# Attention units kept in one partition half and packed from SBUF, with another order of work in the opening

### What does this kernel compute?

```python
# x: (16, 256, 256) fp32; 16 heads of 16; 8 experts, top 1, hidden 512
xn = layernorm(x)
q, k, v = xn @ Wq + bq, xn @ Wk + bk, xn @ Wv + bv       # split into 16 heads
att = softmax(einsum('bnhd,bmhd->bnmh', q, k) / 4, axis=2)
s = einsum('bnmh,bmhd->bnhd', att, v) + xn
logits = xn @ router_w.T                                # top expert, sigmoid score
routed = sum_e down_e(up_e(xr_e) * silu(gate_e(xr_e)))  # xr_e = xn * score, 0 elsewhere
shared = (silu(xn @ sg) * (xn @ su)) @ sd
out = x + s * silu(routed + shared)
```

### What does the change do?

- A unit now lies in one partition half: slots 0 and 1 of the ring in the lower, 2 and 3 in the upper, all eight heads in the columns, which are twice as many. Units w and w + 2, whose matmuls are interleaved, lie in opposite halves. Maxima go to QP by two DMAs, not four.
- `qk_d` is gone: six DMAs copy q and k parts from `stag` in SBUF into `QP` and `KP`. `stag` is free for unit w + 2 when the packing of unit w has landed.
- SyncE stores the sums of a pair at the start of odd steps, not at the end of even ones. `OTs` has two buffers.
- In the opening, ScalarE normalises, with a scale and a bias, where VectorE did; the first two batches are transposed from SBUF, not read back from `xn_d`. Units 0 and 1 are spread between the logits, and the routing's later parts run in steps 0 and 1.

The diff, cut; sizes, semaphore counts and head numbering that follow from the above are left out:

```diff
+        def place(t, s, r0, r1):
+
+            base = HALF * (s // 2)
+            return t[s % 2][base + r0:base + r1, :]
...
-            def store_qk(i, w):
...
-                sp.wait_ge(qk_hi, count(i, w, 1, 1))
-                sp.wait_ge(qk_lo, count(i, w, 1, 1))
-                sp.dma_start(qk_d[bass.ds(count(i, w), 1), :, :, :, :].rearrange("u a l p t -> p (u a l) t"),
-                             stag[:, w % 2, :, :, :].rearrange("p a l t -> p (a l) t").bitcast(F32)).then_inc(qk_out[s], 16)
...
+                used, made = count(i, w, 8, -8 * (RING - 1)), count(i, w, 1, 1)
...
                 wait(sp, st_ready, used)
-                sp.wait_ge(qk_out[s], stored)
-
...
-                for half in range(2):
-                    sp.dma_start(place(QP, half, 0, 2 * DH), part(0, 0, 2, half)).then_inc(packed[s], 16)
-                    sp.dma_start(place(QP, half, 2 * DH, 3 * DH), part(0, 0, 1, half)).then_inc(packed[s], 16)
-                    sp.dma_start(place(KP, half, 0, DH), part(1, 0, 1, half)).then_inc(packed[s], 16)
-                    sp.dma_start(place(KP, half, DH, 3 * DH), part(1, 0, 2, half)).then_inc(packed[s], 16)
+                sp.wait_ge(qk_hi, made)
+                sp.wait_ge(qk_lo, made)
+                for t, a, parts in ((QP, 0, (0, 1, 0)), (KP, 1, (0, 0, 1))):
+                    for n, l in enumerate(parts):
+                        sp.dma_start(place(t, s, n * DH, (n + 1) * DH).bitcast(F32).rearrange("d (h t) -> d h t", t=N),
+                                     stag[:, w % 2, a, l, :].bitcast(F32)).then_inc(packed[s], 16)
...
-                for half in range(2):
-                    for l in range(2):
-                        row = HALF * half + MROW + l
-                        sp.dma_start(QP[s][row:row + 1, :].bitcast(F32).rearrange("o (r q) -> o r q", q=P),
-                                     mm[8 * half:8 * half + 8, l, :].bitcast(F32)).then_inc(m_in[s], 16)
+                for l in range(2):
+                    sp.dma_start(place(QP, s, MROW + l, MROW + l + 1).bitcast(F32).rearrange("o (r q) -> o r q", q=P),
+                                 mm[:, l, :].bitcast(F32)).then_inc(m_in[s], 16)
...
             store_xn(0)
+            sp.wait_ge(pads_set, RING // 2)
+            pack(0, 0)
             for hf in range(2):
                 sp.wait_ge(xn_out[hf], 16)
-            for b in range(2):
-                rows(b, b, xst, xst_in)
+            rows(2, 0, xst, xst_in)
             store_xn(1)
-            sp.wait_ge(xt_ready, 1)
-            rows(2, 0, xst, xst_in)
+            pack(0, 1)
             store_xn(2)
-            sp.wait_ge(pads_set, RING)
-            store_qk(0, 0)
-            pack(0, 0)
-            store_qk(0, 1)
-            store_xn(3)
-            pack(0, 1)
-            store_qk(0, 2)
             pack(0, 2)
             max_rows(0, 0)
-            store_qk(0, 3)
-            store_qk(0, 4)
+            store_xn(3)
             for hf in range(2):
...
             def step(i, w):
                 m, b = w % 2, i * 2 + w // 2
-                first = isinstance(i, int) and RING * i + w == 0
+                if m == 1 and not (isinstance(i, int) and RING * i + w == 1):
+                    sp.wait_ge(normed, count(i, w, 1, -1))
+                    store_s(b - 1)
                 if exists(i, w, 3):
                     pack(i, w + 3)
-                if not first and exists(i, w, AHEAD - 1):
-                    store_qk(i, w + AHEAD - 1)
                 if exists(i, w, 1):
                     max_rows(i, w + 1)
...
-                if m == 0 and not first:
-                    sp.wait_ge(normed, count(i, w, 1, 0))
-                    store_s(b - 1)
...
                 if not (isinstance(i, int) and RING * i + w < 2):
                     s, use = slot_use(i, w - 2)
-                    act.wait_ge(qk_out[s], use * 16)
+                    act.wait_ge(packed[s], use * 96)
...
+            def normalise(c):
+
+                act.wait_ge(moments_done, c + 1)
+                for j in range(GT):
+                    t = c * GT + j
+                    if c == 2 and j == 0:
+                        act.wait_ge(xt_ready, 2)
+                    if c >= 2:
+                        act.wait_ge(tr_ready, (c - 2) * GT + j + 1)
+                        if j % (GT // 2) == 0:
+                            act.wait_ge(xn_out[2 * j // GT], (c - 1) * 16)
+                    a_.activation(xnr[:, c % 2, j, :], x_all[:, t, :], ACT.Identity, bias=shift[:, t:t + 1],
+                                  scale=rstd[:, t:t + 1]).then_inc(xn_ready, 1)
+
             roots(0)
-            copy_t(0)
+            normalise(0)
             roots(1)
-            copy_t(1)
-            roots(2)
             xt_copy(0, 0)
+            xt_copy(1, 1)
             act.wait_ge(const_in, 16 * 6)
             hi_parts(0, 0)
-            xt_copy(1, 1)
+            roots(2)
+            normalise(1)
+            hi_parts(0, 1)
+            roots(3)
+            copy_t(0)
+            normalise(2)
+            hi_parts(0, 2)
+            max_hi(0, 0)
+            copy_t(1)
+            hi_parts(0, 3)
+            normalise(3)
+            xt_copy(2, 0)
             copy_t(2)
-            roots(3)
-            hi_parts(0, 1)
+            hi_parts(0, 4)
             copy_t(3)
-            hi_parts(0, 2)
             act.wait_ge(neg_max, 1)
             a_.activation(score[:, :], tmp[:, :], ACT.Exp, scale=-1.0).then_inc(exp_max, 1)
-            max_hi(0, 0)
-            hi_parts(0, 3)
-            xt_copy(2, 0)
-            hi_parts(0, 4)
...
             def o_copy(i, w, gr):
                 act.wait_ge(pv_done, count(i, w, 2, gr + 1))
-                wait(act, ot_ready, count(i, w, 1, 0))
-                a_.activation(OTs[:, gr, :], ps[:, PV, gr * N:(gr + 1) * N], ACT.Copy).then_inc(o_copied, 1)
+                wait(act, ot_ready, count(i, w, 1, -1))
+                a_.activation(OTs[:, w % 2, gr, :], ps[:, PV, gr * N:(gr + 1) * N], ACT.Copy).then_inc(o_copied, 1)
...
-            def normalise(c):
-                for j in range(GT):
...
-                    v.tensor_scalar(xnr[:, j, :], x_all[:, t, :], mv[:, t, 0:1], rstd[:, t:t + 1],
-                                    ALU.subtract, ALU.mult).then_inc(xn_ready, 1)
+                v.scalar_tensor_tensor(shift[:, some], mv[:, some, 0], -1.0, rstd[:, some], ALU.mult, ALU.mult)\
+                 .then_inc(moments_done, 1)
...
-            for c in range(3):
-                moments(c)
-                if c == 2:
-                    xt_rest(0, 0)
-                normalise(c)
-                if c > 0:
-                    take_logits(2 * c - 2)
-                    take_logits(2 * c - 1)
+            moments(0)
+            moments(1)
+            xt_rest(0, 0)
+            xt_rest(1, 1)
             dve.wait_ge(const_in, 16 * 6)
             lo_parts(0, 0)
-            xt_rest(1, 1)
+            moments(2)
+            lo_parts(0, 1)
             moments(3)
...
             take_logits(6)
             take_logits(7)
-            lo_parts(0, 2)
             route_top1()
-            dve.wait_ge(pads_set, RING + 1)
-            v_copy(1, 0, 0)
-            for c in range(SC):
-                if c == SC // 2:
-                    v_copy(2, 0, 1)
-                reduce_chunk(0, 0, c)
-            max_lo(0, 0)
-            route_counts()
-            lo_parts(0, 3)
-            xt_rest(2, 0)
-            route_slots()
-            route_rows()
-            lo_parts(0, 4)
             for c in range(SC):
                 reduce_chunk(0, 1, c)
-            route_tables()
+            route_counts()
...
+                ahead(0)
                 if not first and exists(i, w, AHEAD - 1):
                     lo_parts(i, w + AHEAD - 1)
                 if exists(i, w, 1):
                     max_lo(i, w + 1)
-                ahead(0)
...
+                if first:
+                    route_slots()
...
+                if first:
+                    route_rows()
+                if isinstance(i, int) and RING * i + w == 1:
+                    route_tables()
...
                 wait(pe, s_reduced, count(i, w, SC, (-1, 0, -2)[c] if c < 3 else c - 2))
...
+                    col = (2 * hp + h) * N
+                    return mmul(SA[c % 3][:, h, :], q[:, col + j * P:col + (j + 1) * P], k[:, col:col + N],
+                                start=True, stop=True, tile_position=(HALF * (s // 2), 0))
...
+            def xt_early(b):
+
+                pe.wait_ge(xn_ready, 2 * b + 2)
+                wait(pe, xt_lo, b)
+                for j in range(2):
+                    for k in range(KD):
+                        ins = transpose(ps[:, TRN, k * N + j * P:k * N + (j + 1) * P],
+                                        xnr[:, 0, 2 * b + j, k * P:(k + 1) * P])
+                ins.then_inc(xt_ready, 1)
+
...
+            xt_early(0)
+            xt_early(1)
             pe.wait_ge(w3_split, 1)
-            pe.wait_ge(xt_lo, 1)
```

(172 more changed lines are left out.)

28 lines of the change are left out of this document (8 added, 20 removed).

### What does the profiler show before the change?

The page is one execution under the profiler, slowest core; times in us unless marked ns, Lnnn a source line. Parts: engine busy times, 40 slices in busy tenths (PEclk is TensorE's granted clock), DMA queues, the critical chain, the costliest instruction groups (busy, mean ns, idle before and its releaser), DMA issues.

```text
span 773.1 us, 17968 instructions
## 1 busy us (share of the span) xinstructions
PE 671.0 (87%) x5438; PEld 544.2 (70%) x5439; DVE 431.7 (56%) x933; ACT 332.4 (43%) x693; POOL 295.3 (38%) x330
## 2 busy tenths in 40 slices
PE   1777699797988898989889999999999889889985
PEld 0546466565666665666448888888888888889984
DVE  6756878676687777787513444444444434334342
ACT  1342267565666666666643223333332323333331
POOL 6000155333333334320000647469000466656666
PEclk9675599899899999999859999999999999999998
DMA  9472586867677877776015433332111333334442
GB/s 282 149 227 76 140 225 201 208 173 203 181 200 190 210 191 212 191 200 175 17 34 165 135 132 133 115 132 78 54 54 35 116 123 128 115 110 132 126 137 82
DMA packets 85330, 111.91 MB, mean 145 GB/s; under 512 B 10960, under 2 KB 73296, under 8 KB 85296
## 3 DMA queue, kind: packets, MB, share of 16 engines
q1 hardware_dynamic: 78304, 89.57, 40.8%
q0 software_dynamic: 6992, 21.90, 9.0%
HBM read 71.31 MB, written 39.58 MB: 143 GB/s over the span
## 4 chain that ended last, share of the span: by engine, by line
PE 50%; SPq 13%; DMA 11%; issue 8%; DVE 8%; POOL 6%; ACT 3%; POOLq 0%; DVEq 0%; ACTq 0%
PE ps L1409 21%; PE ps L1156 7%; DMA QP<-mm 5%; PE ps L1250 4%; PE ps L1274 4%; PE ps L1436 4%; SPq L382 3%; DMA qk_d<-stag 3%; PE ps L1203 2%; PE ps L1500 2%; PE ps L1210 2%; DVE mx L986 2%; SPq L373 2%; SPq L371 2%; SPq L370 2%
## 5 line engine op out<-in xcount | busy, mean ns | idle before, releaser
L986 DVE TENSOR_REDUCE mx<-ps 128x2 f32<-128x512 f32 x256 | 163.1, 679 | 16.1 <-PE ps L1226 15.4
L1250 PE MATMUL ps<-QP,KP 50*128 50x256 f32 x512 | 106.9, 329 | 32.3 <-DMA QP<-mm 20.8
L1250 PEld LDWEIGHTS ps<-QP,KP 50*128 50x128 f32 x512 | 74.6, 201 | 69.5 <-issue 40.5
L1226 PE MATMUL ps<-KP,QP 48*128 48x256 f32 x512 | 105.9, 328 | 2.8 <-DVE mx L986 2.6
L1409 PE MATMUL ps<-WHI,xTf 128*128 x312 | 101.0, 406 | 0.6 <-ACT xTf L774 0.6
L1436 PE MATMUL ps<-xT,SHI 128*128 128x256 f32 x512 | 88.4, 285 | 0.9 <-ACT xT L795 0.8
L736 ACT ACTIVATE late<-ps 128x512 f32<-128x512 f32 x128 | 72.5, 591 | 29.4 <-PE ps L1250 29.0
L1226 PEld LDWEIGHTS ps<-KP,QP 48*128 48x128 f32 x512 | 73.8, 199 | 4.7 <-DVE mx L986 3.8
L1436 PEld LDWEIGHTS ps<-xT,SHI 128*128 128x128 f32 x512 | 73.7, 194 | 1.3 <-issue 1.0
L736 ACT ACTIVATE PT<-ps 128x512 f32<-128x512 f32 x128 | 69.7, 596 | 10.9 <-PE ps L1250 10.4
L1094 DVE TENSOR_TENSOR hTs<-ps,hTs 128x512 fp32r<-128x512 f32 x39 | 27.0, 692 | 79.8 <-ACT hTs L786 79.8
(11 more groups left out here) (164 smaller groups left out, 1368.5 us busy)
## 6 DMA issues: line engine op xcount, KB each, us to landing
qk_d<-stag SPq DMA_DIRECT2D x32, 512.0 KB, 3.7
QP<-qk_d SPq DMA_DIRECT2D x64, 128.0 KB
KP<-qk_d SPq DMA_DIRECT2D x64, 128.0 KB
WRAW<-in_wgu POOLq DMA_DIRECT2D x16, 512.0 KB, 5.1
xin<-xs_d SPq DMA_DIRECT2D x39, 128.0 KB, 2.1
ys_d<-yb SPq DMA_DIRECT2D x39, 128.0 KB, 1.7
x_all<-in_x SPq DMA_DIRECT2D x4, 1024.0 KB, 9.7
xn_d<-xnr SPq DMA_DIRECT2D x8, 512.0 KB, 3.0
```

Of the source, the lines that this page charges most:

```text
L986: v.reduce_max(mx[:, w % 2, at_h:at_h + 2, j], SA[c % 3], AX.X).then_inc(s_reduced, 1)
L1226: return mmul(SA[c % 3][:, h, :], QP[s][rows, col + j * P:col + (j + 1) * P], KP[s][rows, col:col + N], start=True, stop=True, tile_positi ...
L1250: return mmul(ps[:, ST + c % 2, h * N:(h + 1) * N], KP[s][rows, col + kt * P:col + (kt + 1) * P], QP[s][rows, col:col + N], start=True, st ...
```

### How long did it take before?

| what | us |
|---|---|
| median of 3 runs | 772.63 |
| the profiled execution's own time | 774.72 |
| its span | 773.1 |
| TensorE busy (share of the span) | 671.0 (87%) |
| VectorE busy | 431.7 (56%) |
| ScalarE busy | 332.4 (43%) |
| GpSimd busy | 295.3 (38%) |
| first product of q and k begins at | 35.76 |

### What did the forecast say?

Attention units, mostly TensorE matmul work, were taken to set the time from about 95 to 398 us, so only waits could go. 772.6 us less 18 (units) and 8 (opening) gave about 747 us, range 734 to 763.

### Faster or slower?

The edit cost 1.5% of the run time.

The changed kernel takes 781.86 us (777.7 to 788.08, 4 runs), the kernel before 772.59 us beside it: a ratio of 1.0154 with a 95% interval of 1.0104 to 1.0204. It is slower. Executions of one kernel differ by up to 3% (25 later ones of the kernel before ran from 756.7 to 780.8 us). A ratio leaves out executions that ran slow at a lower granted clock, so it can differ from that of the medians; the time stamps of the traces are therefore read beside the totals.

A forecast was written before the change was run, and what follows sets the result against it.

The forecast's parts named there:

- normalising goes to ScalarE, the first two batches skip the trip through DRAM, so the first q and k come near 20 us: Opening: first q and k near 20 us, not 36, and a shorter wait for normalised rows; counted at 8 us.
- the queue: Opening: with all logits still preceding the second unit's scores, ScalarE's copies for the logits line up; no separate size given.
- The gain in the steps: Attention units, about 95 to 398 us: shorter waits for maxima, separate weighted-sum buffers and an earlier first reduction; about 18 us.
- 16 of the 20.8 us: Attention units: part of TensorE's wait for the maxima's copy into QP won back by later sums and fewer copies.
- the 9.3: Attention units, about 95 to 398 us: time of one unit in us, said to be mostly matmul work.
- The 2 to 4 us: Attention units: gain from weighted sums no longer sharing a buffer with the transposes, and from the earlier first reduction.
- The way to a slower kernel that was named: 31 steps: slow 1 KB-row copies hold staging buffers, ScalarE waits, 1.3 us a step, 787 us; slower by over 1%: 0.06.

### Why was the prediction wrong?

**The main cause of the measured outcome is the rearranged opening.** The first exponential of the attention units came at 100.1 us, where it came at 87.9 us before. With the new units, packing and store of sums kept and the opening of the kernel before put back, it came at 84.6 us and the kernel took 767.9 us, not 781.9. (In two kernels with the same old opening and the old units it came at 87.9 and 85.3 us, so a difference of some 3 us is not clear of the spread; this one is.)

**The step that failed: "normalising goes to ScalarE, the first two batches skip the trip through DRAM, so the first q and k come near 20 us", worth 8 us.** The first half held: the first product of q and k began at 22.6 us, not 35.8. But it is not what the opening ends with. The steps start when the second unit's scores are done and the counts of the routing are read, and both stand behind the logits of all 32 tiles. These the new order delays: they end at 90.0 us, not 57.3. The prediction had said that the logits come first and that ScalarE's copies form the queue, and then priced the queue at nothing. Nor is it enough to have the logits early. With all of them ahead of the first unit's scores, and ScalarE still normalising, they ended at 66.8 us and the first exponential still came at 97.5, since the scores of the first two units then stood behind them.

**Order and engine both cost, the order more.** "Order" is here all of the opening but the engine that normalises: the place of the logits, the transposes from SBUF, the split of the routing. The new order with VectorE normalising reached the first exponential at 97.1 us, the old order with ScalarE normalising at 92.0, against 84.6 with neither and 100.1 with both. Two parts of the order are shown. ScalarE's first logits copy stood behind the root of the last eight tiles, which waits for VectorE's moments; with that copy moved up, 5.1 us came back. And from 62 to 90 us, after the first unit's scores, TensorE and ScalarE hand three groups of logits to and fro while VectorE is busy for 4.4 of 28 us (length, then busy times of TensorE, its weight loads, VectorE and ScalarE):

```profile
62.00:90.00 28.00, 19.24 (x178) 12.90 (x176) 4.42 (x15) 16.20 (x45) 0.00 (x0) 0.80 0.43 101
```

How the rest of the 12.5 us divides was not run.

**ScalarE is the wrong engine for this piece.** One tile of 128 x 256 took it 588 ns and eight in a row 4.04 us; on VectorE eight took 2.67 us when nothing held them, and VectorE has no part in the transposes of the logits and their copies of 128 x 256. With the normalising alone moved to ScalarE, in the old order, it cost 7.4 us of the opening (92.0 against 84.6), and the kernel took 778.3 us, not 767.9. In the kernel with all logits ahead of the scores 15.5 us of the chain are ScalarE's normalising, all but the first 4.0 us of it between the copies for the logits. The Trainium skill, ScalarE: Activation LUTs, section "What ACT_TABLE_LOAD costs", gives 186 ns + 0.833 ns an element and about 93 ns for each operand that is a column of the tile; for 256 elements and two such operands that is an estimate of 585 ns. The trace agrees with its 588 ns.

**The gain in the steps: the wait shrank, and the time did not follow.** Foreseen were 16 of the 20.8 us in which TensorE waits for the copy of the row maxima, and 18 us in all. The wait fell by 7.7 us. The 32 units took 306.0 us, where they took 312.1 before (9.8 us each, not the 9.3 that the prediction gives and does not use). But in the other kernels with the new units, leaving out the one with the maxima ahead of the packing, they took 304.0 to 309.3 us behind variants of the new opening, and 309.2 and 313.4 behind the old order; in the kernel before with only the sums stored later they took 310.5. So what gain there is was seen with the new opening alone, and that the new units and their packing gained anything by themselves is not shown. Beside this stands TensorE's granted clock. In the 250 us that begin 20 us after the first exponential it was 0.96 and 0.97 in the two kernels with the old units, 0.90 to 0.94 in these six with the new ones, where TensorE was busy for 227 to 234 us, not 221 to 226. The kernel before, the changed one, and the new units under the old opening:

```profile
107.94:357.94 250.00, 221.37 (x2267) 156.46 (x2265) 187.45 (x395) 158.90 (x346) 91.98 (x129) 0.97 0.74 196
```

```profile
120.12:370.12 250.00, 229.67 (x2323) 162.49 (x2316) 194.38 (x422) 160.07 (x352) 103.39 (x146) 0.94 0.77 152
```

```profile
104.58:354.58 250.00, 233.90 (x2292) 165.42 (x2295) 187.36 (x398) 157.61 (x348) 90.83 (x126) 0.90 0.76 144
```

Why the clock is lower with the new units no run shows. Three things were missed about the wait. First, nearly all of its fall is the later store of sums: done alone in the kernel before, it brought the wait to 13.9 us, where the whole change brought it to 13.1. Second, six packing copies are no less work than eight. Both kernels' chains show SyncE at one round of packing (start, duration); before:

```profile
218.73 0.33 SPq L370
...
222.32 0.37 SPq L373
```

and after:

```profile
226.27 0.62 SPq L362
...
230.42 0.55 SPq L370
...
231.01 7.23 DMA QP<-mm
```

Eight copies took 222.69 - 218.73 = 4.0 us to issue, the six 4.0 us (226.27 to 230.24), since each of the six takes some 0.60 us. Then the maxima land 7.23 us later, behind them. Third, four of the five waits that are left end some 12 to 13 us after GpSimd began to load weights of an expert (at 226.42 us, for one, with the wait over at 238.46), and in these steps the DMA engines are full. Stretches of the changed kernel (length, busy times, clock, DMA share, GB/s):

```profile
229.00:239.00 10.00, 7.21 (x75) 5.50 (x71) 6.20 (x14) 5.40 (x13) 4.93 (x5) 1.00 1.09 214
239.00:247.40 8.40, 8.40 (x95) 5.94 (x95) 7.17 (x16) 5.82 (x13) 1.44 (x4) 1.00 0.55 110
...
264.50:276.70 12.20, 8.62 (x89) 6.31 (x85) 7.36 (x16) 6.58 (x16) 6.22 (x9) 0.92 1.03 199
276.70:287.20 10.50, 10.50 (x97) 7.19 (x97) 7.54 (x16) 5.91 (x14) 3.14 (x6) 0.77 0.29 78
```

The DMA share is over 1 in the two loading steps (from 229 and from 264.5 us) and 0.29 to 0.78 in others. The row from 276.7 us shows a slower step behind one of the waits: after 3.4 us of it the step that follows, with the same work as the one from 239 us, ran at a granted clock of 0.77 and took 10.5 us; the one from 239 us followed a wait of 2.6 us, ran at 1.00 and took 8.4. That the wait lowered the clock is not shown. The 2 to 4 us that the prediction added for a second buffer of the weighted sums and an earlier reduction were not run alone. Why the shorter waits of the kernel with only the sums stored later gave no time is not settled; the share of steps at the lower clock differs from execution to execution.

**The way to a slower kernel that was named did not occur, but it is near.** The prediction priced staging buffers held by slow packing at 1.3 us a step. In the changed kernel ScalarE waits for them in only 5 steps, 13.2 us in all, where the maxima are late as well. That the 787 us given for this way lie near the measured 781.9 is chance. With the maxima's copies issued ahead of the packing, it waited 100.6 us in 27 steps and the kernel took 864.4 us: here a copy that was issued later held up the engine that refills its source.

### What carries over to other kernels?

Before moving a piece from a busy engine to a free one, look at what the free engine does in that stretch: if it already hands tiles to and fro with TensorE, the piece lands in a series, and its time counts (here 7.4 us of the opening). When an opening is rearranged so that the first product comes earlier, follow the whole chain to what the opening ends with instead: here the last logits came 33 us later, and with the logits put first the units' scores came later. Count copies by the time of their issue, not by their number, and see what else fills the DMA engines in the steps that wait.

### What did the runs show of the hardware that was not expected?

- Fewer bytes were hardly less DMA work. On SyncE's queue 72.26 MB in place of 89.57 (19% less) took 39.5% of the engines' time in place of 40.8%, with nearly as many packets (78272 and 78304). The Trainium skill, DMA: Bandwidth & Descriptors, section "Specifications", gives 512 B as the least transfer for line rate. By that alone the time should have gone down with the bytes, since all but 9392 of the kernel's 85297 packets are as large or larger; the queue as a whole does not bear it out, and what fills its time was not isolated. Before and after:

```profile
q1 hardware_dynamic: 78304, 89.57, 40.8%
```

```profile
q1 hardware_dynamic: 78272, 72.26, 39.5%
```

- The time in which SyncE issues a copy does not go by its bytes. 128 KB from `stag` into 16 partitions of `QP` took a median of 599 ns. In the kernel before, 512 KB from `stag` to DRAM took 413 ns, 128 KB from DRAM 332 or 370 ns, and 4 KB of maxima 635 ns. What sets it was not isolated. The first row is of the changed kernel, the others are of the kernel before (shortest, median and longest in ns, first and last start in us):

```profile
L362 SPq DMA_DIRECT2D QP<-stag x96: 546/599/1169, 27.6 to 366.2; - x96
```

```profile
L351 SPq DMA_DIRECT2D qk_d<-stag x32: 372/413/433, 40.7 to 357.7; - x32
L370 SPq DMA_DIRECT2D QP<-qk_d x64: 311/332/1461, 43.5 to 363.6; - x64
L382 SPq DMA_DIRECT2D QP<-mm x128: 634/635/1159, 72.3 to 382.3; - x128
```

- TensorE's granted clock in the opening: after the idle time from 30.2 to 41 us it was 0.50, the lower of its two levels (1.2 of 2.4 GHz), from 41 to 55 us; a transpose of logits took 0.47 us there and 0.33 us at 67 us. That the idle time is the reason is not shown: before, it was 0.50 from 50 to 57.3 us as well, behind a wait of 2.2 us.

```profile
41.00:55.00 14.00, 12.15 (x71) 8.97 (x72) 1.91 (x8) 6.75 (x18) 0.00 (x0) 0.50 0.44 99
```
